# Local attention: exponential per head from PSUM, with the negated row maximum as bias

### What does this kernel compute?

```python
def local_attention(q, k, v):          # b, 8 heads, n = 1024, d = 64
    bq = q.reshape(b, h, w, WINDOW, d) * QK_SCALE      # WINDOW = 64, QK_SCALE = 8
    ...
    sim = jnp.einsum('bhwid,bhwjd->bhwij', bq, bk)     # a window looks at itself and the one before
    ...
    sim = jnp.where(mask, -jnp.finfo(sim.dtype).max, sim)
    attn = jax.nn.softmax(sim, axis=-1)
    out = jnp.einsum('bhwij,bhwjd->bhwid', attn, bv)
```

### Which lines change?

The row maximum is negated as it is taken. The subtraction on VectorE is gone. ScalarE takes the exponential of each head by itself, 128 columns, straight from PSUM with the negated maximum as a bias per row, the four even heads first, then the four odd ones, with a signal after each four. The factor 8 moves from the exponential into the rotation table of q. TensorE transposes the four heads of a bank as soon as they are there, into the bank that they were read from; the order of the heads in the transposed probabilities changes with it. The idle matmuls ahead of the transposes write to another bank (`ps_a`) and no longer wait for the similarities to be read.

```diff
@@ -789,7 +789,7 @@
                 after(pe, heads_ready, count["value"])
 
             def sim_space_free():
-                after(pe, shifted, count["sim"])
+                after(pe, exp_ready, 2 * count["sim"])
                 for half in range(2):
                     after(pe, probs_kept[half], count["probs"])
 
@@ -867,14 +867,13 @@
                 count["sim"] += 1
 
             def turn_probs(n, idle=0):
-                m = own_in(n)
-                sim_space_free()
-                keep_warm(idle, ps_sim[:, 0, :])
-                pe.wait_ge(exp_ready, n + 1)
+                keep_warm(idle, ps_a)
                 for half in range(2):
-                    for h in range(4 * half, 4 * half + 4):
-                        mm = nc.tensor.transpose(ps_sim[:, half, (h % 4) * P:(h % 4 + 1) * P],
-                                                 sim_probs[:, n % 2, h, :], identity[:, :])
+                    pe.wait_ge(exp_ready, 2 * n + half + 1)
+                    after(pe, probs_kept[half], count["probs"])
+                    for k in range(4):
+                        mm = nc.tensor.transpose(ps_sim[:, half, k * P:(k + 1) * P],
+                                                 sim_probs[:, n % 2, 2 * k + half, :], identity[:, :])
                     mm.then_inc(probs_turned, 1)
                 count["probs"] += 1
 
@@ -882,13 +881,16 @@
                 i = n % V_RING
                 after(pe, v_mixed[(n - 1) % 2], 32 * ((n - 1) // 2 + 1))
                 pe.wait_ge(v_mixed[n % 2], 32 * (n // 2 + 1))
-                for h in range(LH):
-                    if h % 4 == 0:
-                        turn_space_free(h // 4)
-                        pe.wait_ge(probs_kept[h // 4], n + 1)
+                for half in range(2):
+                    turn_space_free(half)
+                for g in range(LH):
+                    half, k = divmod(g, 4)
+                    h = 2 * k + half
+                    if k == 0:
+                        pe.wait_ge(probs_kept[half], n + 1)
                     o = big[1][:, h // 4, (h % 4) * (LD + 1):(h % 4 + 1) * (LD + 1)]
-                    nc.tensor.matmul(o[0:64], probs_t[:, n % 2, h, 0:64], v_mix[:, i, h, :], start=True, stop=True)
-                    mm = nc.tensor.matmul(o[64:P], probs_t[:, n % 2, h, 64:P], v_aug[:, i, h, :],
+                    nc.tensor.matmul(o[0:64], probs_t[:, n % 2, g, 0:64], v_mix[:, i, h, :], start=True, stop=True)
+                    mm = nc.tensor.matmul(o[64:P], probs_t[:, n % 2, g, 64:P], v_aug[:, i, h, :],
                                           start=True, stop=True)
                 mm.then_inc(values_done, 1)
                 count["value"] += 1
@@ -1234,9 +1236,14 @@
                                      bias=norm_bias[:, :]).then_inc(inv_norm_ready, 1)
 
             def exp_sims(n):
-                act.wait_ge(shifted, n + 1)
-                flat = sim_probs[:, n % 2].rearrange("p h k -> p (h k)")
-                nc.scalar.activation(flat, flat, ACT.Exp, scale=QK_SCALE).then_inc(exp_ready, 1)
+                act.wait_ge(top_ready, n + 1)
+                after(act, probs_turned, 2 * (n - 1))
+                for half in range(2):
+                    for k in range(4):
+                        h = 2 * k + half
+                        op = nc.scalar.activation(sim_probs[:, n % 2, h, :], ps_sim[:, half, k * P:(k + 1) * P],
+                                                  ACT.Exp, bias=neg_top[:, n % 2, h:h + 1])
+                    op.then_inc(exp_ready, 1)
 
             def keep_probs(n):
                 m = own_in(n)
@@ -1542,15 +1549,8 @@
 
             def top_sims(n):
                 dve.wait_ge(sim_done, n + 1)
-                nc.vector.tensor_reduce(top[:, n % 2, :].rearrange("p (h a) -> p h a", a=2), sims, AX.X, ALU.max
-                                        ).then_inc(top_ready, 1)
-
-            def shift_sims(n):
-                dve.wait_ge(top_ready, n + 1)
-                after(dve, probs_turned, 2 * (n - 1))
-                nc.vector.tensor_tensor(sim_probs[:, n % 2].rearrange("p (h a) k -> p h a k", a=2), sims,
-                                        top[:, n % 2, :].rearrange("p (h a b) -> p h a b", a=2, b=1)
-                                        .broadcast_to((P, LH // 2, 2, P)), ALU.subtract).then_inc(shifted, 1)
+                nc.vector.tensor_reduce(neg_top[:, n % 2, :].rearrange("p (h a) -> p h a", a=2), sims, AX.X, ALU.max,
+                                        negate=True).then_inc(top_ready, 1)
 
             outs = big[1][:, :, 0:4 * (LD + 1)].rearrange("p a (h d) -> p a h d", d=LD + 1)
 
@@ -1651,7 +1651,6 @@
                 if not ends_chunk(s) and tile(s, 2) is not None:
                     divide_heads(tile(s, 2))
                 top_sims(tile(s, 1))
-                shift_sims(tile(s, 1))
                 if not ends_chunk(s + 1):
                     rotate_cos(s)
 
@@ -1661,7 +1660,6 @@
             start_total(NEXT)
             norm_mid(NEXT, ps_b)
             top_sims(TILES - 1)
-            shift_sims(TILES - 1)
             divide_heads(TILES - 2)
             divide_heads(TILES - 1)
             gated_hidden(NEXT, 0, ps_d)
@@ -1686,7 +1684,7 @@
     scale = np.tile(base[None, :] ** power[:, None], (1, 2))
     sign = np.where(np.arange(LD) < LD // 2, -1.0, 1.0)
     rope = np.empty((len(tok), 2, 2, LD), np.float64)
-    for w, s in enumerate((scale, 1.0 / scale)):
+    for w, s in enumerate((scale * QK_SCALE, 1.0 / scale)):
         rope[:, 0, w] = np.cos(freqs) * s
         rope[:, 1, w] = np.sin(freqs) * sign * s
     ropes = [np.ascontiguousarray(rope[at:at + TILED].reshape(QT, P, 2, 2, LD).transpose(1, 2, 0, 3, 4)
```

More of the change, by code:

```diff
@@ L225, in build @@
             "norms", "clipped", "log_norm", "inv_norm"))
-        top = sb("top", [P, 2, LH])
+        neg_top = sb("neg_top", [P, 2, LH])
         inv_sum = sb("inv_sum", [P, 2, LH])
@@ L288, in build @@
         v_mixed = [sem(f"v_mixed{i}") for i in range(2)]
-        top_ready, shifted, exp_ready, probs_turned, values_done, inv_sum_ready, heads_ready = map(sem, (
-            "top_ready", "shifted", "exp_ready", "probs_turned", "values_done", "inv_sum_ready",
+        top_ready, exp_ready, probs_turned, values_done, inv_sum_ready, heads_ready = map(sem, (
+            "top_ready", "exp_ready", "probs_turned", "values_done", "inv_sum_ready",
             "heads_ready"))
```

### Where does the old version spend its time?

One profiled execution on the slowest core, in us unless ns is written; L12 is line 12 of the kernel. 1 busy time (PEld: TensorE's weight loads), 2 busy tenths in 40 slices (PEclk: granted clock), 3 DMA queues, 4 the chain that ended last, 5 costly groups with the idle time before them and its releaser, 6 DMA issues.

```text
span 323.5 us, 5755 instructions; the slowest of 8 cores (320.0 to 323.5 us)
## 1 busy us (share of the span) xinstructions
PE 276.1 (85%) x2169; PEld 138.4 (43%) x2169; DVE 234.2 (72%) x325; ACT 185.0 (57%) x367; POOL 65.8 (20%) x96
## 2 busy tenths in 40 slices
PE   6576778999999999989989678897897977878795
PEld 2543222333333333323344244575464646644554
DVE  4995999988787878751027998889499498567562
ACT  2146036667777776788826444476467546634463
POOL 8960011010111101017200233302033033011000
PEclk9678999999999999999999999999999999599999
DMA  5304111161315240000001401000110110010001
GB/s 124 96 21 138 42 40 40 29 208 33 114 38 109 43 123 5 16 3 6 4 3 30 105 0 35 0 3 0 35 33 2 34 35 2 0 35 1 2 0 37
DMA packets 11993, 13.14 MB, mean 41 GB/s; under 512 B 2577, under 2 KB 8991, under 8 KB 11967
## 3 DMA queue, kind: packets, MB, share of 16 engines
q1 hardware_dynamic: 11967, 12.78, 14.9%
HBM read 8.23 MB, written 1.57 MB: 30 GB/s over the span
## 4 chain that ended last, share of the span: by engine, by line
PE 48%; DVE 32%; issue 8%; ACT 8%; DMA 1%; POOL 1%; ACTq 0%; DVEq 0%; POOLq 0%
PE big L687 11%; PE big L634 10%; PE big L674 9%; DVE row_max L1431 7%; DVE x_norm L1372 3%; DVE unit L1516 3%; DVE top L1545 3%; PE big L969 2%; DVE turned L1527 2%; PE big L837 2%; DVE turned L1538 2%; PE big L808 2%; DVE norms L1495 2%; PE big L876 2%; PE big L696 1%
## 5 line engine op out<-in xcount | busy, mean ns | idle before, releaser
L1431 DVE TENSOR_REDUCE row_max<-big 128x1 f32<-128x1024 f32 x80 | 95.0, 1221 | 16.5 <-PE big L634 15.7
L1150 ACT ACTIVATE probs<-big 128x512 f32<-128x512 f32 (+1 forms) x160 | 81.0, 557 | 22.7 <-PE big L674 22.3
L634 PE MATMUL big<-k_stack,q_stack 128*128 128x512 bf16 x160 | 57.2, 390 | 5.4 <-DVE row_max L1431 4.1
L674 PE MATMUL big<-q_stack,k_stack 128*128 128x512 bf16 (+1 forms) x256 | 55.5, 288 | 1.1 <-ACT probs L1150 0.7
L376 POOL TENSOR_TENSOR turn_sin<-unit,table 128x512 f32<-128x512 f32 x19 | 24.7, 1318 | 108.4 <-DVE unit L1516 108.4
L687 PE MATMUL big<-probs,v_slots 128*16 128x290 f32 x512 | 43.1, 412 | 0.1
L634 PEld LDWEIGHTS big<-k_stack,q_stack 128*128 128x128 bf16 x160 | 14.6, 98 | 39.5 <-DVE row_max L1431 17.2
L674 PEld LDWEIGHTS big<-q_stack,k_stack 128*128 128x128 bf16 x256 | 19.1, 98 | 25.1 <-ACT probs L1150 13.6
L1495 DVE TENSOR_REDUCE norms<-squares 128x16 f32<-128x1024 f32 x10 | 12.2, 1218 | 14.8 <-ACT squares L1218 14.7
L808 PE MATMUL big<-wqkv,x_in 128*128 128x512 f32 x40 | 19.2, 602 | 2.7 <-DVE unit L1516 2.2
L1239 ACT ACTIVATE sim_probs<-sim_probs 128x1024 f32<-128x1024 f32 x10 | 10.6, 1057 | 16.1 <-DVE sim_probs L1551 16.1
(11 more groups left out here) (179 smaller groups left out, 461.6 us busy)
## 6 DMA issues: line engine op xcount, KB each, us to landing
v_mix<-v_aug SPq DMA_DIRECT2D x20, 130.0 KB, 2.4
wqkv<-in_L_ffn_wqkv SPq DMA_DIRECT2D x2, 768.0 KB
k_rows<-parts SPq DMA_DIRECT2D x2, 384.0 KB, 3.1
w<-in_L_ffn_w SPq DMA_DIRECT2D x1, 682.0 KB
k_stack<-k_rows SPq DMA_DIRECT2D x14, 48.0 KB
rope<-in_rope SPq DMA_DIRECT2D x1, 640.0 KB
x_tok<-in_x SPq DMA_DIRECT2D x2, 256.0 KB, 5.2
wout<-in_L_ffn_wo SPq DMA_DIRECT2D x1, 512.0 KB
```

The lines of the kernel that those rows point to most:

```text
L634: mm = nc.tensor.matmul(ring[t % 2][:, half, :], q_stack[:, p, q * P:(q + 1) * P], k_stack[a][:, p, half * CH:(half + 1) * CH], start=True ...
L674: mm = nc.tensor.matmul(ps_score[at % BANKS][:, cols], k_stack[a][:, p, kt * P:(kt + 1) * P], q_stack[:, p, own], start=True, stop=True)
L1150: nc.scalar.activation(dst, src, ACT.Exp, scale=ATT_SCALE).then_inc(bank_read, 1)
L1431: nc.vector.tensor_reduce(row_max[:, p % 2, a, q:q + 1], ring[t % 2][:, :, :].rearrange("p a k -> p (a k)"), AX.X, ALU.max).then_inc(ring_ ...
```

### What were the times without the change?

| what | value |
|---|---|
| time, median of 3 runs | 326.32 us (326.13 to 349.84) |
| span of the profiled execution, slowest core | 323.5 us |
| spans of the 8 cores | 320.0 to 323.5 us |
| VectorE busy | 234.2 us (72%) |
| ScalarE busy | 185.0 us (57%) |
| TensorE busy | 276.1 us (85%) |
| subtraction, 10 tiles | 12.2 us, 1225 ns each |
| exponential of local attention, 10 tiles | 10.6 us, 1057 ns each |
| VectorE and ScalarE busy in 182 to 220 us | 33.27 and 19.17 of 38 us |

### What was predicted before the run?

VectorE was taken as nearly full in a steady step, with the loop closing through ScalarE. Gains 2 x 0.1 + 3 x 0.45 + 3 x 0.5 + 0.9 = 4 us, of which 3 kept: 323.3 us, range 319.8 to 327.5 us.

### Faster or slower?

The edit hardly moved the run time (+0.41%).

The changed kernel takes 326.84 us (median of 15 runs) against 326.02 us for the kernel before (15 runs): a ratio of 1.0041, 95% interval 1.0028 to 1.0055. It is slower by 0.4%, where 323.3 us was forecast. Ratios are worked out from fast runs alone (two of the 15 runs before, 346.36 and 349.84 us, were slow), so they are not the quotients of the medians.

The account below looks back on a forecast made before the run.

Parts of the forecast that it names:

- 0.5 us in each of the three steps behind an MLP chunk: Three steps after the chunk-ending ones: VectorE is the later side, so losing the subtraction gains 0.5 us each.
- 0.9 us in the tail: Last two tiles: 0.9 us gained together, as transposes of even heads run beside the exponentials of odd ones.
- ScalarE pays nearly all of it back: Steady steps: VectorE loses 1.23 us, but eight exponentials take 2.1 us instead of 0.96; squares 0.1 us earlier per tile.
- 0.45 us in the chunk-ending steps: Three steps finishing an MLP chunk: hidden products 1.2 us earlier, exponential after a table load 1.1 us longer; gain 0.45 us each.
- The strongest way out: ScalarE in ten tiles: small activations don't overlap, eight take 3.0 us, 0.9 us more each; loss of some 5 us, 331 us.

### Why was the prediction wrong?

**The main cause.** A gain of about 3 us was forecast, and the kernel became 0.8 us slower, 326.84 us against 326.02 us. Each tile of q and k is rotated by VectorE's product with the cosine, GpSimd's product with the sine (two instructions) and VectorE's sum of both. The subtraction had stood between the row maximum and the cosine product, and had kept the cosine, which reads two operands in SBUF, apart from the sine product, which does too. Without it the cosine starts 1.0 us after the sine; in four of ten tiles the second half of the sine is then held until the cosine is done, the pair takes 3.47 us instead of 2.48 us, and VectorE, relieved of 12.2 us of work, waits 5.3 us for GpSimd before it can finish the rotation. The sum starts 4.88 us after the tile's normalisation in three of these tiles and 5.24 us in the fourth, against 4.90 us before. The sine starts 1.30 us after the normalisation; with its 2.48 us and the cosine's 1.22 us one behind the other, they end at 5.0 us (an estimate from these rows), with or without the subtraction, which had run beside the sine. So taking it off gained nothing there.

TensorE waits behind it and on five of eight cores falls to the lower clock for part of the next step. With the sine cut to a quarter of its columns the changed kernel took 321.1 us instead of 326.8 us, and three of the stretches behind a collision lost 0.6 to 0.9 us each, the end of the kernel 0.5 us, and the step after the first collision 0.8 us; the same cut in the kernel before took 0.1 to 0.2 us off each of those stretches and nothing off that step, and 2.8 us in all, by freeing other places. Net of that control the collision costs 2.3 us in the stretches behind it and 0.8 us in the step whose clock fell. With the cosine held back until the sine was done, the kernel took 327.8 us: what costs is that the two products hardly overlap, in either order.

The step of the prediction that failed is thus its gain of 0.5 us in each of the three steps behind an MLP chunk, and part of its 0.9 us in the tail: GpSimd's sine product stood in the sum at nothing. The second cause, the order in which the values use the PSUM banks, stood in it at nothing too, and cost 1.9 us.

**"ScalarE pays nearly all of it back": right in size, wrong as the bound.** Eight exponentials at 0.26 us apiece were estimated to hold ScalarE for 2.1 us; measured, 2.17 us for the eight, the squares 2.00 us behind their start. This was said to leave 0.1 us per steady step. But with two exponentials of 512 columns without a bias in place of the eight, at 1.09 us for both, the three stretches behind a collision stayed at 9.47, 9.59 and 9.47 us. ScalarE was not what they waited for. Elsewhere the small exponentials do cost: 3.4 us in all (326.8 to 323.4 us), of which 1.7 us in the last chunk-ending stretch, where TensorE's clock was higher too (0.89 to 1.00 instead of 0.76 to 0.89), so that this share isn't the exponentials' alone, and 0.8 us at the end of the kernel. Where neither collision nor clock disturbs, a steady step gains 0.17 us (from 10.42 to 10.25 us) or 0.33 us (from 9.84 to 9.51 us, on the three cores that kept the clock); the sum had 0.1 us. The Trainium skill, in "ScalarE: Activation LUTs", section "What ACT_TABLE_LOAD costs", gives 280 ns + 0.833 ns per column for an activation with a bias from a tile, an estimate of 387 ns here; the trace has 383 ns and agrees. It says that back-to-back activations overlap by about 93 ns, which would put the eight 0.29 us apart; here they came 0.26 us apart, and the measurement decides.

**"0.45 us in the chunk-ending steps": right in size for two of three, not in its premise.** The forecast had the hidden products come 1.2 us earlier; they came 0.6 us earlier, as they then waited 0.55 us for TensorE. How 0.45 us followed from that and from an exponential longer by 1.1 us wasn't worked out, so the fit is partly luck. The first two stretches that hold them went from 17.38 us to 17.02 and 16.96 us, 0.36 and 0.42 us. The third went the other way, from 17.98 to 18.49 us, with TensorE's clock low in it in both kernels (0.77 to 0.89 from 275 to 290 us).

**"0.5 us in the steps after them": wrong.** Two of the three went from 9.61 to 9.58 us and from 9.25 to 9.44 us (the third runs into the tail). VectorE was the later side there before, as forecast: its passes from the normalisation to the sum of the rotation followed one another without a gap. But the forecast looked at VectorE and ScalarE alone, and not at what GpSimd does in the same stretch. With the sine cut to a quarter they were 8.81 and 8.87 us, 0.8 and 0.4 us below the kernel before, of which 0.1 us each is the cut's own.

**"0.9 us in the tail": wrong.** From the last normalisation to the end it took 34.58 us before and 34.59 us after. Two things took it. The collision is there too (in the last tile the sum starts 4.87 us after the normalisation, 4.91 us before), and the even heads come first: their values go to both PSUM banks, so the first of them waits until both are free, 0.99 us for the last tile. With the values of the even heads put into one bank and those of the odd into the other, the tail took 33.89 us and the kernel 324.95 us instead of 326.84 us. The diff shows this wait, moved from the middle of the loop to its head, and the prediction didn't count it.

**What the trace of before already showed.** In its first tile the kernel before runs the cosine straight behind the normalisation, beside a single sine instruction of half the pair's work. Timeline of that place, core 0:

```profile
179.39 1.22 DVE L1527 TENSOR_TENSOR turned<-unit,table 128x1024 f32<-128x1024 f32 x1
179.50 2.23 POOL L376 TENSOR_TENSOR turn_sin<-unit,table 128x512 f32<-128x512 f32 x1 [19.92 <-DVE unit L1516]
```

One sine instruction takes 2.23 us here, and two take 2.48 us in the other tiles: it was held for 1.0 us by the cosine that began 0.11 us ahead of it. The Trainium skill, "SBUF — State Buffer", section "Who interferes with whom", states that a VectorE instruction with two SBUF inputs contends with a GpSimd instruction that reads SBUF, and that issue order decides who blocks. These traces agree on both: 2.48 against 3.48 us where the second half of the sine comes behind the cosine, and a cosine of 1.79 us instead of 1.22 us where, with the sine cut to 20 of each 32 columns, it comes behind that half.

**The range.** The strongest way out was priced as ScalarE not overlapping small activations. They overlap. That two engines' passes from SBUF would meet wasn't among the ways at all, so that 326.8 us lies inside the range, in its slow half, is luck.

**Left open.** The shares do not add up exactly (3.1 us net for the collision and the clock behind it, 1.9 us for the order of the values, against 3.8 us missing): both feed the same idle stretches of TensorE, and whether the clock falls differs from core to core. A kernel with both repaired and all its work kept wasn't tried. The idle matmuls ahead of the transposes, which the change lets start earlier, weren't put back alone, so their part in TensorE's idle time is open. In the first of the four tiles 0.35 us of the sum's delay lies behind the end of the sine and has no cause in the traces. Why the third chunk stretch grew by 0.5 us wasn't taken apart beyond the clock.

### What carries over to other kernels?

Before taking a pass off an engine, look at what moves up into its place, and what runs on the neighbouring engine at that moment: a VectorE pass with two SBUF operands that slides beside a GpSimd pass that reads SBUF makes one of them wait out the other. A VectorE pass from PSUM ran beside the sine here at no cost, and taking it off gained nothing. Look for the pair side by side elsewhere in the trace of before; here the first tile had it, with 2.23 us for one instruction. When results change their order, check which buffers the first of them now touches: a wait for half a buffer can become a wait for all of it.

### What did the runs show of the hardware?

- VectorE's tensor_tensor with both inputs in SBUF and GpSimd's tensor_tensor from SBUF hardly overlapped: the later one was held, GpSimd by 1.0 us (3.48 against 2.48 us for the pair), VectorE by 0.57 us (1.79 against 1.22 us). The row maximum and the subtraction, which read PSUM, lasted 1.21 to 1.23 us beside the sine and slowed neither.
- A VectorE tensor_scalar from SBUF to SBUF was held too: 1.11 us beside the sine, 0.41 us with the sine cut short.
- A 128-column exponential from PSUM with a bias lasts 383 ns; eight in a row hold ScalarE for 2.0 us, against 0.97 us for two of 512 columns without a bias.
- After 1.34 and 0.94 us of idle time on TensorE, the clock fell on five of eight cores (0.88 in the stretch of 14 us) and the step took 10.7 to 10.9 us instead of 9.51 us; the same program and the same gaps left the other three at the upper level. A single gap of 1.53 us, with the sine cut to a quarter, left all eight there.
